# GpSimd's ternary rounding in pieces of 256 columns, and the exponential of a_log behind the first attention group

## The diff under test

GpSimd's ternary rounding worked in instructions of 128 x 1024; now each of its steps is issued as four instructions of 128 x 256, and each waits only for the instruction four before it. The low-rank addition is cut the same way. ScalarE's exponential of a_log, and the wait for its load, move from before the first turn to behind the last exponential of the first group.

```diff
-            def ternary(w, s, half, up, lo):
-                step(pool.tensor_tensor(up, w, half, ALU.subtract))
-                step(pool.tensor_scalar(up, up, 0.0, None, ALU.is_gt))
...
-                return pool.tensor_tensor(w, up, s, ALU.mult)
+            def ternary(quarters, done=None):
+
+                def each(op):
+                    for n, (w, s, half, up, lo) in enumerate(quarters):
+                        step.wait(len(quarters))
+                        step.note(op(w, s, half, up, lo))
+
+                each(lambda w, s, half, up, lo: pool.tensor_tensor(up, w, half, ALU.subtract))
+                each(lambda w, s, half, up, lo: pool.tensor_scalar(up, up, 0.0, None, ALU.is_gt))
+                each(lambda w, s, half, up, lo: pool.tensor_tensor(lo, w, half, ALU.add))
+                each(lambda w, s, half, up, lo: pool.tensor_scalar(lo, lo, 0.0, None, ALU.is_lt))
+                each(lambda w, s, half, up, lo: pool.tensor_tensor(up, up, lo, ALU.subtract))
+                each(lambda w, s, half, up, lo: pool.tensor_tensor(up, up, w, ALU.subtract))
+                each(lambda w, s, half, up, lo: pool.tensor_tensor(up, up, w, ALU.add))
+                for n, (w, s, half, up, lo) in enumerate(quarters):
+                    step.wait(len(quarters))
+                    last = pool.tensor_tensor(w, up, s, ALU.mult)
+                    if done and n == len(quarters) - 1:
+                        last.then_inc(done, 1)
+                    else:
+                        step.note(last)
+
+            def quarters_of(w, s, half):
+                quarters = [slice(n * E, (n + 1) * E) for n in range(4)]
+                return [(w[n], s[n], half[n], up[:, q], lo[:, q]) for n, q in enumerate(quarters)]
+
+            def columns(x):
+                return [x[:, n * E:(n + 1) * E] for n in range(4)]
...
             for c in range(KC):
-                step(ternary(prep["wfc2"][:, c, :], prep["scale"], prep["half"], up, lo))
+                ternary(quarters_of(columns(prep["wfc2"][:, c, :]), columns(prep["scale"]), columns(prep["half"])))
             for c in range(KC):
                 pool.wait_ge(extra_out, first_rank + 2 * (c + 1))
-                pool.tensor_tensor(prep["wfc2"][:, c, :], prep["wfc2"][:, c, :], prep["low_rank"][:, c, :], ALU.add)\
-                    .then_inc(ternary_done, 1)
+                for n, (w, low) in enumerate(zip(columns(prep["wfc2"][:, c, :]), columns(prep["low_rank"][:, c, :]))):
+                    step.wait(1 if n == 0 else 4)
+                    last = pool.tensor_tensor(w, w, low, ALU.add)
+                    if n < 3:
+                        step.note(last)
+                last.then_inc(ternary_done, 1)
...
-            step(ternary(prep["wpj2"][:, 0:4, :], wide, wide_half, wide_up, wide_lo))
-            ternary(prep["wpj2"][:, 4:8, :], wide, wide_half, wide_up, wide_lo).then_inc(ternary_done, 1)
+            for a in (0, 4):
+                ternary(quarters_of([prep["wpj2"][:, a + n, :] for n in range(4)], [prep["scale2"]] * 4,
+                                    [prep["half2"]] * 4), ternary_done if a else None)
...
-            act.wait_ge(prep["a_log_in"], 16)
-            act.activation(prep["a_rep"][:, :], prep["a_rep"][:, :], ACT.Exp).then_inc(a_exp, 1)
             for done in parts_out:
...
                     act.activation(probs[n % NP][:, 0:tokens], slot(e)[:, 0:tokens], ACT.Exp).then_inc(exp_done, 1)
+                    if n == units - 1:
+                        act.wait_ge(prep["a_log_in"], 16)
+                        act.activation(prep["a_rep"][:, :], prep["a_rep"][:, :], ACT.Exp).then_inc(a_exp, 1)
```

More of the change, by code:

```diff
@@ L1078, in _ @@
             for c in range(KC):
-                step(ternary(prep["wfc2"][:, c, :], prep["scale"], prep["half"], up, lo))
+                ternary(quarters_of(columns(prep["wfc2"][:, c, :]), columns(prep["scale"]), columns(prep["half"])))
             for c in range(KC):
                 pool.wait_ge(extra_out, first_rank + 2 * (c + 1))
-                pool.tensor_tensor(prep["wfc2"][:, c, :], prep["wfc2"][:, c, :], prep["low_rank"][:, c, :], ALU.add)\
-                    .then_inc(ternary_done, 1)
+                for n, (w, low) in enumerate(zip(columns(prep["wfc2"][:, c, :]), columns(prep["low_rank"][:, c, :]))):
[4 more added lines that the diff above has]
+                last.then_inc(ternary_done, 1)
             step(pool.tensor_scalar(prep["half2"], prep["scale2"], 0.5, None, ALU.mult))
-            wide, wide_half = (x.unsqueeze(1).to_broadcast([P, 4, E]) for x in (prep["scale2"], prep["half2"]))
-            wide_up, wide_lo = (x.rearrange("p (c e) -> p c e", c=4) for x in (up, lo))
-            step(ternary(prep["wpj2"][:, 0:4, :], wide, wide_half, wide_up, wide_lo))
-            ternary(prep["wpj2"][:, 4:8, :], wide, wide_half, wide_up, wide_lo).then_inc(ternary_done, 1)
+            for a in (0, 4):
+                ternary(quarters_of([prep["wpj2"][:, a + n, :] for n in range(4)], [prep["scale2"]] * 4,
+                                    [prep["half2"]] * 4), ternary_done if a else None)
             pool.wait_ge(prep["wx_in"], 16)
```

## What the kernel has to compute

```python
h = tok(x)                                # einsum over i and d
h = concatenate([h, txt], axis=1)         # 640 tokens x 256
h = h + attention(layernorm(h))           # 16 heads of 16, relative-position bias
h = h + ffn(layernorm(h))                 # squared relu, then 5 spiking steps
h = h + state_space(layernorm(h))         # A = -exp(A_log), a scan over tokens
h = h + bit_ffn(layernorm(h))             # ternary weights:

def _bitlinear(x, w_latent):
    scale = clip(mean(abs(w_latent), axis=1, keepdims=True), 1e-05, None)
    tern = clip(round(w_latent / scale), -1.0, 1.0)
    w = w_latent + (tern - w_latent)
    return x @ (w * scale).T
# h2 = _bitlinear(x, w_fc) + gate * (x @ v.T @ fast_b.T @ u.T)
# out = _bitlinear(relu(h2)**2, w_proj)
```

## Baseline

| | |
|---|---|
| time, median of 3 runs | 437.62 us (436.8 to 439.0) |
| the profiled execution's own time, span of its slowest core (core 6) | 436.8 us |
| spans of cores 0, 2, 4, 6 | 435.9, 429.1, 436.3, 436.8 us |
| spans of cores 1, 3, 5, 7 | 428.7, 428.5, 432.5, 429.6 us |
| GpSimd's ternary instructions (L1060 to L1082), core 6 | 98.41 to 185.47 us, 24 tensor_tensor and 8 tensor_scalar of 128 x 1024 for the rounding, 2 tensor_tensor for the low-rank addition |
| means of these at 128 x 1024 | 2.35 to 2.43 us (tensor_tensor), 2.77 to 2.78 us (tensor_scalar) |
| GpSimd's last instruction in the stage (L1097) | ends at 190.05 us |
| attention's last matmuls begin | 220.20 us |
| TensorE's wait for the fourth group's stack load | 7.11 us, until 167.23 us |
| core 5, TensorE's wait for the first turn's copy | 2.1 us |
| TensorE, matmuls | 283.1 us busy (65%) |
| VectorE | 270.4 us busy (62%) |
| GpSimd | 189.4 us busy (43%) |
| ScalarE | 154.2 us busy (35%) |

### Its profile

How to read it: one execution, slowest core, us unless ns; L and a number is a source line. 1 busy time by engine, 2 the same in 40 slices (tenths; PEclk the granted TensorE clock), 3 DMA queues, 4 the chain that set the end, 5 groups by cost and what they waited for, 6 DMA issues and landing times. The chain is left out here.

```text
span 436.8 us, 3925 instructions; the slowest of 8 cores (428.5 to 436.8 us)
## 1 busy us (share of the span) xinstructions
PE 283.1 (65%) x1188; PEld 141.2 (32%) x1188; DVE 270.4 (62%) x553; ACT 154.2 (35%) x310; POOL 189.4 (43%) x152
## 2 busy tenths in 40 slices
PE   0991170794576856888869993965455655365993
PEld 0670040341221212323247882421010100044882
DVE  2557031466487794693534499379999999847200
ACT  1174042250333532648724222595222222002220
POOL 2602222089999999920024320007455544521340
PEclk9996595695686996999999997795555555565999
DMA  6997856765700193030000000052310000000000
GB/s 167 319 206 101 197 147 161 168 130 140 154 5 1 24 210 140 14 100 2 0 1 2 0 2 0 1 145 72 72 26 0 0 0 1 0 0 2 13 12 29
DMA packets 17229, 30.11 MB, mean 69 GB/s; under 512 B 2668, under 2 KB 13052, under 8 KB 16692
## 3 DMA queue, kind: packets, MB, share of 16 engines
q1 hardware_dynamic: 16116, 26.50, 25.8%
q10 hardware_dynamic: 1088, 3.33, 2.4%
HBM read 23.35 MB, written 6.53 MB: 68 GB/s over the span
## 5 line engine op out<-in xcount | busy, mean ns | idle before, releaser
L1223 DVE CUSTOM_DVE_ANT_0 pair<-pair,bias_q 128x640 f32<-128x640 f32 x64 | 52.6, 833 | 41.1 <-PE pair L229 40.7
L229 PE MATMUL pair<-arena 114*128 114x512 bf16 (+1 forms) x128 | 33.3, 356 | 34.5 <-DMA arena<-qk_dram 23.2
L229 PE MATMUL pair<-arena,sel_rep 96*128 96x512 bf16 x64 | 32.3, 610 | 35.2 <-DVE late L1602 32.2
L1322 ACT ACTIVATE arena<-pair 128x512 f32<-128x512 f32 x60 | 34.7, 597 | 40.5 <-DVE pair L1241 32.7
L211 POOL TENSOR_TENSOR arena<-arena 128x256 f32<-128x256 f32 x32 | 20.9, 653 | 42.6 <-ACT arena L204 42.4
L1241 DVE TENSOR_TENSOR pair<-pair,bias_k 128x256 f32<-128x256 f32 (+2 forms) x60 | 28.2, 473 | 16.8 <-PE pair L1167 16.7
L1390 POOL TENSOR_TENSOR late<-late,arena 128x512 f32<-128x512 f32 x20 | 25.7, 1284 | 26.5 <-DVE late L1616 26.5
L1167 PE MATMUL pair<-arena 114*128 114x512 bf16 (+3 forms) x80 | 29.3, 376 | 11.6 <-DVE small L1223 7.8
L229 PEld LDWEIGHTS pair<-arena 114*128 114x128 bf16 x128 | 9.9, 107 | 59.8 <-issue 27.8
L1523 ACT ACTIVATE wqkv<-pair,a_rep 128x512 f32<-128x512 f32 x22 | 15.1, 687 | 37.3 <-DVE late L1616 21.0
L229 PEld LDWEIGHTS pair<-arena,sel_rep 96*128 96x128 bf16 x64 | 6.0, 106 | 67.1 <-DVE late L1602 56.2
(11 more groups left out here) (164 smaller groups left out, 671.0 us busy)
## 6 DMA issues: line engine op xcount, KB each, us to landing
bias_q<-skew_q SPq DMA_DIRECT2D x16, 192.0 KB, 5.2
bias_k<-skew_k SPq DMA_DIRECT2D x16, 144.0 KB, 5.4
arena<-in_x SPq DMA_DIRECT2D x4, 512.0 KB, 14.3
qk_dram<-arena SPq DMA_DIRECT2D x4, 480.0 KB, 7.2
arena<-qk_dram SPq DMA_DIRECT2D x8, 240.0 KB
dd_dram<-arena SPq DMA_DIRECT2D x4, 384.0 KB, 2.9
arena<-dd_dram SPq DMA_DIRECT2D x12, 128.0 KB, 3.0
arena<-qk_dram SPq DMA_DIRECT2D x8, 160.0 KB
```

Source lines behind the costliest of these rows:

```text
L229: last = pe.matmul(out[:, a:min(a + 512, n)], lhsT, rhs[:, a:min(a + 512, n)], start=start, stop=stop)
L1223: dve.tensor_tensor_reduce(out=slot(e)[:, 0:L], in0=slot(e)[:, 0:L], in1=bias_q[:, w0:w0 + L], scale=1.0, scalar=LOWEST, op0=ALU.add, op1= ...
L1322: act.activation(probs[n % NP][:, 0:tokens], slot(e)[:, 0:tokens], ACT.Exp).then_inc(exp_done, 1)
```

## On the chip

The kernel now needs 1.2% more time.

The changed kernel takes 443.05 us in the median of 4 runs (442.26 to 443.63), against 438.31 us for the kernel before (4 runs, 436.8 to 443.17): a ratio of 1.0118, with a 95% interval of 1.0075 to 1.0161. It is slower, by a little over 1%. The profiled execution's span is 441.8 us, on core 3.

What follows compares the result with a forecast made beforehand. The slowest core's attention stage was taken as bound by start-up waits of the first groups, not busy time; 8 + 2.5 us off 437.6 gives about 427, odd cores perhaps ending near 428; forecast 428 us, range 424 to 432.5.

Steps and rivals of the forecast that it cites:

- the bound on the stall: VectorE's small split steps in SBUF: held off only until GpSimd's instruction ends, so 4 us of excess becomes 1.5, gain 2.5 us.
- The a_log term: First groups of attention: ScalarE copies the first turned maxima without waiting for a_log's load, taking about 8 us off the path.
- The GpSimd term: GpSimd's ternary chain: pieces make 89 to 102 us from 98.4, ending at 187 to 201 instead of 185.5, off the path.
- The claim that stalls in the third split are hidden: Third split: stalls lie under TensorE's 7.11 us wait for the fourth group's stack load, which moves forward with the first scores.
- strongest way to the other side: Longer GpSimd chain outlasts attention and its many pieces hold VectorE off more often: 441 us; slower was given 0.03.

## Afterwards

### Why the prediction was wrong

It forecast 428 us, faster than before; the change made the kernel slower, 443.05 us against 438.31 (ratio 1.0118, interval 1.0075 to 1.0161).

**The main cause** is that GpSimd's pieces of 256 columns are issued back to back, since each waits only for the piece four before it, and a long unbroken run of the tensor_tensor ones among them keeps VectorE's small SBUF steps out for many pieces at a time. A cast of 128 x 20 took 14.55 us on core 3 while 20 tensor_tensor pieces went by, TensorE waited 13.15 us behind it, and that core's span grew by 13.3 us. With the one difference that the first of every four pieces waits for the piece just before it, an idle gap of 0.08 us, no such step took over 0.73 us on any core, and the kernel took 431.21 us, 0.9797 of the time of before (0.9681 to 0.9913).

**The step that failed** is the bound on the stall. The prediction said that VectorE is held off until GpSimd's current instruction ends, so that pieces a quarter as long make stalls of about a third, a gain of 2.5 us. In the second split, where it looked for that gain, TensorE waited 5.44 us on core 6 in the changed kernel, behind a step of 4.58 us, against 4.90 us before; in the third and fourth splits steps of 11 to 15 us came on six of the eight cores. The first half fits the kernel before, where the steps took at most 2.33 us beside GpSimd instructions of 2.35 to 2.77 us, and an idle gap followed each of them (one began at 116.27 us and took 2.41, the next began at 118.75). The prediction carried this over to a stream without gaps. It read the length of the pieces in the diff and passed over the wait distance, which was the part that mattered: with pieces of the same size but a wait on each, the longest step was 0.74 us. Whether instructions of 1024 columns without gaps would stall VectorE as long was not run. The Trainium skill, "SBUF — State Buffer", section "SBUF: two separate sides", says of the port pair that VectorE and GpSimd share that whoever starts first gets it for the whole instruction and the other fully blocks. The kernel before agrees, with steps of 2.2 us beside instructions of 2.36 us; in the changed kernel the measurement goes further, since the wait of 14.55 us lasted over 21 instructions (20 tensor_tensor pieces and the first tensor_scalar piece), and the measurement decides. The same page's "Who interferes with whom" names casts, and tensor_tensor with both inputs in SBUF, as what contends. The traces agree: a cast was stretched to 14.55 us and a tensor_tensor to 11.20, while the bias addition, with one input in PSUM, took 583 ns in the mean at 128 x 384 on core 3 between 100 and 205 us, against 588 before.

**The a_log term was right in kind and too large.** The prediction took 8 us off the path by letting ScalarE copy the first turned maxima without waiting for a_log. The wait did go: the copy moved from 112.38 to 102.95 us on core 6. But with the exponential moved alone, the kernel took 436.34 us, 0.9946 of before (0.9898 to 0.9993), some 2.4 us less. On cores with a granted clock above 0.76, the even ones, whose wait was 6.8 to 7.8 us in the profile before, spanned 3.8 us less in the median (426.0 against 429.8), and the odd ones, whose wait was 0.9 to 2.9 us, spanned 0.9 us less. Core 2 shows it in the profile before: TensorE waited 6.77 us for that copy there too, yet the core's span was already 429.1 us, where cores 0, 4 and 6, which also waited 3.3 to 4.9 us behind their second split, had 435.9 to 436.8. So the 8.0 and 7.8 us that cores 0 and 4 gained in the changed kernel are not the a_log term alone, and that they equal the forecast is in part luck. Part of the time won was lost again at a later wait: with the exponential moved alone, TensorE waited 2.95 to 4.37 us behind the fourth split on the even cores, against 0.92 to 0.98 us before. The rest was not traced. With the weights cut into pieces and the exponential in its old place, the kernel took 445.35 us (1.0201, 1.0112 to 1.029), so the pieces cost more than the move gave.

**Had GpSimd paused, the total would have come near the forecast, by other shares.** The same kernel with a pause after each four pieces was at 0.9797 of before, and with the exponential alone at 0.9946. From these, an estimate: of 437.6 us the move gave some 2.4 us and the pieces without long stalls some 6.5, where the prediction had 8 and 2.5. The intervals of the two ratios overlap, so the shares are rough.

**The GpSimd term was right.** The prediction had the ternary chain end between 187 and 201 us instead of at 185.5, off the path. It ended at 196.55 us on core 6 (202.2 on core 3), and GpSimd still idled 11.4 to 43.3 us before the next stage on the eight cores. Where it would start to bind was seen with a longer chain: with a pause after every piece, GpSimd finished its part at 212.7 us on core 6 and the next stage began 1.5 us later, for a time of 436.1 us.

**The claim that stalls in the third split are hidden** under a wait for a stack load of 7.11 us held for core 6 before, where the stall was 2.2 us. It left out the odd cores: on core 3 the load wait was 0.80 us before and 2.32 in the changed kernel, and a stall of 14.55 us could not hide.

**The range and the chances** were too sure. The prediction named contention from many pieces as its strongest way to the other side, with a time of 441 us, and gave slower only 0.03. That this time is near the measured one is in part luck: the chain did not outlast attention, and VectorE was not held off more often but for much longer at a time.

### What to carry to other kernels

When GpSimd works beside VectorE, look at the gaps between its instructions as well as at their length: cutting wide instructions into pieces helped VectorE here only where GpSimd paused now and then, and one wait on the previous instruction per four pieces was enough. Search the trace for VectorE steps on SBUF operands whose longest duration is many times their usual one; a mean over a line hides them, since here the bad one was one of four. Measure the two halves of a change by themselves when one moves work in time, because the phase decides which steps meet the bad stretch.

### What was unexpected of the hardware

- A VectorE step of 0.18 us can wait 14.55 us behind a back-to-back stream of GpSimd instructions of about 0.73 us each. GpSimd starts the next piece before the last has ended: four pieces of 0.73 us took 2.77 us.
- Runs of tensor_scalar pieces were harmless where a split fell into them: 0.32 to 0.47 us per step on core 0. Yet a short tensor_scalar of 16 columns between fours of tensor_tensor pieces opened the stream on the even cores (longest steps of 2.9 to 3.26 us) and not on the odd ones in their last split (8.34 to 11.20 us).
- A pause of 0.08 us after each four pieces was enough for VectorE to get in after every single piece of the next four (0.64, 0.65 and 0.65 us). No run here tells how the choice is made. The Trainium skill, "GPSIMD Engine Reference", section "2.1 Instruction dispatch", says that each of GpSimd's cores starts the next instruction as soon as it has finished its own share of the one before. That would fit the overlap of the pieces and a port that never falls free, but no run here shows it, and it can't be the whole account: the four pieces behind a pause also follow back to back, and VectorE got in between them.
